# Self-attention by heads: three banks per kind of product, the split of the maxima on GpSimd, and their turn as one product and one DMA

### What is the reference?

```python
def _mha(x, w_qkv, w_o):
    qkv = x @ w_qkv
    q, k, v = heads(split(qkv, 3))
    q, k = _rope(q, cos, sin), _rope(k, cos, sin)
    scores = einsum('bhqd,bhkd->bhqk', q, k) / sqrt(HD)
    scores = where(causal, scores, -inf)
    attn = softmax(scores, axis=-1)
    y = einsum('bhqk,bhkd->bhqd', attn, v)
    return y.transpose(0, 2, 1, 3).reshape(b, s, d) @ w_o
```

### Which lines change?

- Each kind of score product gets three banks instead of two. The two `sums` banks become two halves of one bank, and the two banks of the turned maxima become one.
- The five operations on VectorE that split the maxima into bf16 parts move to GpSimd, where they share the list with the issues of the stores. VectorE keeps the reductions and one minimum.
- The parts lie as 24 columns side by side, so the turn is one product with 24 weight columns in place of eight with 3. ScalarE copies 24 x 128 numbers instead of 3 x 1024, into a tile of its own, and a DMA issued by SyncE lays them in three rows of QS. `probabilities` wait for that DMA. SyncE's list takes these DMAs and the loads of the heads together.
- Places in the step move: the turn from 0.2 to 0.26; the probabilities of a unit from 1.5 to 2.5 steps after its start to 1.75 to 2.75; the sums from two clusters at 2.7 and 3.2 to four between 3.06 and 3.69; the copy of the sums from 3.4 to 3.76.

```diff
 first_slot = [8 * t if t < 4 else 32 + 4 * (t - 4) for t in range(TPB)]
-BY_QUERY, BY_KEY, SUMS, MAXIMA = 0, 2, 4, 6
+BY_QUERY, BY_KEY, SUMS, MAXIMA = 0, 3, 6, 7
 STACK = len(PART_PAIRS) * HD
...
     todo.sort()
-    half = [x for x in todo if x[0] < 4]
-    return [half, todo[len(half):]]
+    return [[x for x in todo if lo <= x[0] < lo + 2] for lo in (0, 2, 4)] + [[x for x in todo if x[0] >= 6]]
 clusters = summands()
...
 def exp_turns(s):
 
-    return ([(s - 2, i, (i + .5) / n2 - .5) for i in range(n2 // 2, n2) if 2 <= s < U + 2] +
-            [(s - 1, i, (i + .5) / n2 + .5) for i in range(n2 // 2) if 1 <= s < U + 1])
+    turns = [((i + .5) / n2 + 1.75, i) for i in range(n2)]
+    return [(s - int(at_), i, at_ - int(at_)) for at_, i in turns if 0 <= s - int(at_) < U]
 
...
     def tmp(nm_, shape, dt=F32):
...
     PT = [tmp(f"PT{i}", [P, 48, P]) for i in range(2)]
-    part_max = tmp("part_max", [P, 2 * TPB])
+    part_max2 = tmp("part_max", [P, B, 2 * TPB])
     rest = tmp("rest", [P, 2, TPB])
-    N3 = tmp("N3", [P, B, TPB, 3], BF16)
+    N3 = tmp("N3", [P, B, 3 * TPB], BF16)
+    turned = tmp("turned", [3 * TPB, B, P], BF16)
     SB = [tmp(f"SB{i}", [SR, QW]) for i in range(2)]
...
         @block.sync
         def _(sp):
-            for h in range(2, H):
-                if h >= 3:
-
-                    sp.wait_ge(by_key_out, at(by_key_out, 2 * (h - 2) * n2))
-                for load in stack_load(h, QS, KS):
-                    load(sp)
+            for s in range(1, U + 1):
+                h, b = (s - 1) // B, (s - 1) % B
+                sp.wait_ge(max_copied, at(max_copied, s))
+                sp.dma_start(QS[h % 3][MAX, b * S:(b + 1) * S], turned[:, b, :]).then_inc(max_stacked[b], 16)
+                h = s // 2 + 1
+                if s % 2 == 0 and h < H:
+                    if h >= 3:
+
+                        sp.wait_ge(by_key_out, at(by_key_out, 2 * (h - 2) * n2))
+                    for load in stack_load(h, QS, KS):
+                        load(sp)
 
         @block.tensor
         def _(pe):
...
                 m = u * n1 + i
-                if m >= 2:
-                    pe.wait_ge(max_found, at(max_found, m - 1))
+                if m >= 3:
+                    pe.wait_ge(max_found, at(max_found, m - 2))
                 col = 0
...
                     diagonal = k0 + n == (j + 1) * P
-                    ins = nc.tensor.matmul(ps[:, BY_QUERY + m % 2, col:col + n], q[0:STACK, b * S + j * P:b * S + (j + 1) * P],
+                    ins = nc.tensor.matmul(ps[:, BY_QUERY + m % 3, col:col + n], q[0:STACK, b * S + j * P:b * S + (j + 1) * P],
                                            k[0:STACK, b * S + k0:b * S + k0 + n], start=True, stop=not diagonal)
                     if diagonal:
-                        ins = nc.tensor.matmul(ps[:, BY_QUERY + m % 2, col + n - P:col + n], identb[:, :], causal, start=False, stop=True)
+                        ins = nc.tensor.matmul(ps[:, BY_QUERY + m % 3, col + n - P:col + n], identb[:, :], causal, start=False, stop=True)
                     col += n
...
             def turn_maxima(u):
                 pe.wait_ge(split_ready, at(split_ready, u + 1))
-                for j in range(TPB):
-                    ins = nc.tensor.matmul(ps[MAX, MAXIMA + j // 4, (j % 4) * P:(j % 4 + 1) * P], N3[:, u % B, j, :], identb[:, :],
-                                           start=True, stop=True)
-                ins.then_inc(max_turned, 1)
+                b = u % B
+                if u >= 1:
+                    pe.wait_ge(max_copied, at(max_copied, u))
+                nc.tensor.matmul(ps[0:3 * TPB, MAXIMA, b * P:(b + 1) * P], N3[:, b, :], identb[:, :],
+                                 start=True, stop=True).then_inc(max_turned, 1)
 
             def probabilities(u, i):
...
                 if i == 0:
-                    pe.wait_ge(max_stacked, at(max_stacked, u + 1))
+                    pe.wait_ge(max_stacked[b], at(max_stacked[b], 16 * (u // B + 1)))
                 m = u * n2 + i
-                if m >= 2:
-                    pe.wait_ge(exp_made, at(exp_made, m - 1))
+                if m >= 3:
+                    pe.wait_ge(exp_made, at(exp_made, m - 2))
                 t, q0, q1 = by_key[i]
-                bank = ps[:, BY_KEY + m % 2, :]
+                bank = ps[:, BY_KEY + m % 3, :]
                 ins = nc.tensor.matmul(bank[:, 0:(q1 - q0) * P], KS[h % 3][0:STACK + 3, b * S + t * P:b * S + (t + 1) * P],
...
                     pe.wait_ge(exp_made, at(exp_made, (u + 1) * n2))
-                    if u >= 2:
-                        pe.wait_ge(sums_copied, at(sums_copied, u - 1))
+                    if u >= 1:
+                        pe.wait_ge(sums_copied, at(sums_copied, u))
                 for done, g, t, n in clusters[i]:
                     at_slot = first_slot[t] + (2 * g if t < 4 else g) + (1 if t < 4 and n == 1 else 0)
-                    ins = nc.tensor.matmul(ps[32 * g:32 * g + VW, SUMS + b, (2 - n) * P:2 * P], V[:, b * TPB + t, h, :],
+                    ins = nc.tensor.matmul(ps[32 * g:32 * g + VW, SUMS, b * QW + (2 - n) * P:(b + 1) * QW], V[:, b * TPB + t, h, :],
                                            PT[b][:, at_slot:at_slot + n, :].rearrange("p c q -> p (c q)"),
...
                 ops = [(maxima, s, i, (i + .5) / n1) for i in range(n1) if s < U]
-                ops += [(turn_maxima, s - 1, None, .2)] if 1 <= s <= U else []
+                ops += [(turn_maxima, s - 1, None, .26)] if 1 <= s <= U else []
                 ops += [(probabilities, u, i, at_) for u, i, at_ in exp_turns(s)]
-                ops += [(sums, s - 2, 0, .7)] if 2 <= s < U + 2 else []
-                ops += [(sums, s - 3, 1, .2)] if 3 <= s < U + 3 else []
+                ops += [(sums, s - 3, i, .06 + .21 * i) for i in range(4) if 3 <= s < U + 3]
                 for op, u, i, _ in sorted(ops, key=lambda o: o[3]):
...
         @block.vector
         def _(dve):
-            for i in range(2):
-                nc.vector.memset(ps[:, SUMS + i, 0:QW], 0.0)
+            nc.vector.memset(ps[:, SUMS, :], 0.0)
             for u in range(U):
                 b = u % B
+                part_max = part_max2[:, b, :]
+                if u >= 2:
+                    dve.wait_ge(split_ready, at(split_ready, u - 1))
                 for i, blocks in enumerate(by_query):
...
                     nc.vector.tensor_reduce(part_max[:, to:to + 12 * (nb - 1) + 1:12],
-                                            ps[:, BY_QUERY + m % 2, 0:n].rearrange("p (c n) -> p c n", c=nb),
+                                            ps[:, BY_QUERY + m % 3, 0:n].rearrange("p (c n) -> p c n", c=nb),
                                             AX_X, ALU.max, negate=True).then_inc(max_found, 1)
                 dve.wait_ge(max_found, at(max_found, (u + 1) * n1))
-                m = 5 * u + 1
-                nc.vector.tensor_tensor(part_max[:, 4:TPB], part_max[:, 4:TPB], part_max[:, TPB + 4:2 * TPB], ALU.min).then_inc(max_step, 1)
-                dve.wait_ge(max_step, at(max_step, m))
-
-                nc.vector.tensor_copy(N3[:, b, :, 0], part_max[:, 0:TPB]).then_inc(max_step, 1)
-                dve.wait_ge(max_step, at(max_step, m + 1))
-                nc.vector.tensor_tensor(rest[:, 0, :], part_max[:, 0:TPB], N3[:, b, :, 0], ALU.subtract).then_inc(max_step, 1)
-                dve.wait_ge(max_step, at(max_step, m + 2))
-                nc.vector.tensor_copy(N3[:, b, :, 1], rest[:, 0, :]).then_inc(max_step, 1)
-                dve.wait_ge(max_step, at(max_step, m + 3))
-                nc.vector.tensor_tensor(rest[:, 1, :], rest[:, 0, :], N3[:, b, :, 1], ALU.subtract).then_inc(max_step, 1)
-                dve.wait_ge(max_step, at(max_step, m + 4))
-                nc.vector.tensor_copy(N3[:, b, :, 2], rest[:, 1, :]).then_inc(split_ready, 1)
+                nc.vector.tensor_tensor(part_max[:, 4:TPB], part_max[:, 4:TPB], part_max[:, TPB + 4:2 * TPB], ALU.min).then_inc(max_whole, 1)
 
         @block.scalar
         def _(act):
...
                     act.wait_ge(result_stored[b], at(result_stored[b], 16 * 5 * (u // B)))
-                nc.scalar.copy(SB[b][:, :], ps[0:SR, SUMS + b, 0:QW]).then_inc(sums_copied, 1)
+                nc.scalar.copy(SB[b][:, :], ps[0:SR, SUMS, b * QW:(b + 1) * QW]).then_inc(sums_copied, 1)
 
             def copy_maxima(u):
-                h, b = u // B, u % B
+                b = u % B
                 act.wait_ge(max_turned, at(max_turned, u + 1))
-                nc.scalar.copy(QS[h % 3][MAX, b * S:(b + 1) * S],
-                               ps[MAX, MAXIMA:MAXIMA + 2, :].rearrange("p n q -> p (n q)")).then_inc(max_stacked, 1)
+                if u >= 2:
+
+                    act.wait_ge(max_stacked[b], at(max_stacked[b], 16 * (u // B)))
+                nc.scalar.copy(turned[:, b, :], ps[0:3 * TPB, MAXIMA, b * P:(b + 1) * P]).then_inc(max_copied, 1)
 
             def exponential(u, i):
...
```

(38 more changed lines are left out.)

### What does the profiler show before the change?

The page is one execution under the profiler, slowest core; times in us unless marked ns, Lnnn a source line. Parts: engine busy times, 40 slices in busy tenths (PEclk is TensorE's granted clock), DMA queues, the critical chain, the costliest instruction groups (busy, mean ns, idle before and its releaser), DMA issues. The chain is left out here.

```text
span 2766.7 us, 40380 instructions
## 1 busy us (share of the span) xinstructions
PE 1959.1 (71%) x12717; PEld 1407.8 (51%) x12717; DVE 1172.8 (42%) x3387; ACT 845.8 (31%) x2452; POOL 709.2 (26%) x1241
## 2 busy tenths in 40 slices
PE   4975899939994978888636750001499994997796
PEld 3324899934453534444526720000499992454696
DVE  3565111144664766666352259821411114465111
ACT  2531111111772346666300121121111111675131
POOL 0120222211550012222102337631022221453121
PEclk8986899977996989999858975555599996898698
DMA  4112999930001222121016622100399972000595
GB/s 145 27 35 77 348 325 326 325 104 0 13 14 39 74 72 48 43 44 29 21 59 228 228 83 44 22 6 1 129 362 323 329 261 87 7 14 20 208 347 201
DMA packets 245908, 350.48 MB, mean 127 GB/s; under 512 B 34199, under 2 KB 197432, under 8 KB 244949
## 3 DMA queue, kind: packets, MB, share of 16 engines
q1 hardware_dynamic: 226645, 311.05, 34.7%
q0 software_dynamic: 18784, 36.08, 3.8%
q10 hardware_dynamic: 320, 1.44, 0.3%
HBM read 290.25 MB, written 47.22 MB: 122 GB/s over the span
## 5 line engine op out<-in xcount | busy, mean ns | idle before, releaser
L1069 PEld LDWEIGHTS banks<-e_xt,w 128*128 128x128 f32 x3488 | 415.3, 195 | 7.2 <-issue 1.4
L1069 PE MATMUL banks<-e_xt,w 128*128 128x128 f32 x3488 | 416.0, 278 | 1.1 <-DMA w<-in_L_ffn_w_dram 1.1
L1082 PE MATMUL banks<-w,XN 128*128 128x256 f32 x1744 | 396.1, 379 | 0.0
L1082 PEld LDWEIGHTS banks<-w,XN 128*128 128x128 f32 x1744 | 322.2, 190 | 39.0
L1121 ACT ACTIVATE XN<-banks 128x512 f32<-128x512 f32 x180 | 107.5, 597 | 654.4 <-PE banks L1069 654.4
L1042 POOL DMA_INDIRECT expert_results<-XN,dest x121 | 119.1, 984 | 588.0 <-DVE XN L1160 480.8
L1902 DVE TENSOR_REDUCE s_part_max<-banks 128x1 f32<-128x512 f32 (+1 forms) x320 | 190.8, 634 | 103.3 <-PE banks L1838 58.0
L1038 POOL DMA_INDIRECT XN<-expert_rows,source x121 | 117.6, 972 | 388.1 <-POOLq L765 218.6
L1943 ACT ACTIVATE s_PT<-banks 128x512 f32<-128x512 f32 (+3 forms) x384 | 173.9, 491 | 122.6 <-PE banks L1861 103.6
L2314 PE MATMUL banks<-t_CRP,XT 128*128 128x256 bf16 x48 | 9.1, 316 | 270.2 <-DVE XT L2399 270.2
L1147 DVE COPY e_xt<-banks 128x128 f32<-128x128 f32 x194 | 47.4, 286 | 351.0 <-PE banks L1060 351.0
(11 more groups left out here) (426 smaller groups left out, 3590.8 us busy)
## 6 DMA issues: line engine op xcount, KB each, us to landing
w<-in_L_ffn_w_dram SPq DMA_DIRECT2D x156, 1024.0 KB, 7.7
w<-in_L_ffn_W_dram SPq DMA_DIRECT2D x38, 1024.0 KB, 9.1
w<-in_L_ffn_w_dram SPq DMA_DIRECT2D x48, 512.0 KB, 4.9
expert_rows<-XN SPq DMA_DIRECT2D x5, 2048.0 KB, 8.3
XN<-expert_results SPq DMA_DIRECT2D x16, 512.0 KB, 6.5
XT<-expert_results SPq DMA_DIRECT2D x12, 512.0 KB, 8.1
s_QS<-q_parts SPq DMA_DIRECT2D x96, 64.0 KB, 2.9
s_KS<-k_parts SPq DMA_DIRECT2D x96, 64.0 KB, 3.0
```

Of the source, the lines that this page charges most:

```text
L1069: ins = nc.tensor.matmul(ps[:, H_OUT + par * 2 + f // 4, f % 4 * P:(f % 4 + 1) * P], w1[:, u, k, f * P:(f + 1) * P], xt[:, par, k, :], sta ...
L1082: ins = nc.tensor.matmul(ps[:, Y_OUT[par], 0:D], hT[:, par, f, :], w2[:, u, f, :], start=(f == 0), stop=(f == fc - 1))
```

### How fast was the old version?

| what | value |
|---|---|
| time, median of 3 runs | 2771.23 us (2770.02 to 2774.86) |
| the profiled execution: time, span | 2768.5 us, 2766.7 us |
| first and last `maxima` product of the loop begin at | 981.7 us, 1310.5 us |
| first and last `copy_maxima` begin at | 991.5 us, 1316.1 us |
| last store of the loop is issued at | 1331.3 us |
| TensorE, VectorE, ScalarE, GpSimd busy from 980 to 1332 us | 287.36, 221.26, 212.33, 83.46 us |

### What did the forecast say?

No engine is full; TensorE, with the most work, stands still 1.79 us per step in waits. Terms of about -1.45 us per step give -46 us over 32 steps, +5 for the pipeline: about 40 us less, 2731 us, between 2708 and 2755.

### What happened to the run time?

Run time went down by 3.0%.

The changed kernel takes 2689.7 us (median of 4 runs, 2683.54 to 2692.29) against 2773.0 us of the kernel before on the same chip: ratio 0.9697, with a 95% interval of 0.9677 to 0.9718. The gain of 83.3 us is twice the forecast 42, and the time lies under the range.

The account below looks back on a forecast made before the run.

Parts of the forecast that it names:

- The wait for the copied maxima vanishes: TensorE's wait for the copy of the maxima into QS, 1.2 us per step, goes: -1.2 x 0.8 per step.
- The turn, from eight products to one: On TensorE the turn falls from 0.62 us to about 0.1; -0.2 us per step for what isn't already overlapped.
- The third bank: Halves TensorE's wait for exponentials that free the score banks, 1.4 us per step; -0.5 us after overlap.
- The split on GpSimd: Five dependent GpSimd operations take some 1.3 to 1.5 us, hardly shorter than on VectorE; +0.2 us per step for a later split.
- the wait for the split staying: TensorE's wait for the split maxima, 20.2 us over the loop or 0.6 per step, stays.
- A pipeline half a step longer: The loop's software pipeline becomes about half a step longer, adding 5 us once against the gain over 32 steps.
- A floor of 8.1 us by TensorE's busy time: TensorE's busy work alone would allow a step of 8.66 - 0.5 = 8.1 us; the forecast step was 9.0.
- The strongest way to a slower kernel: Copy, DMA and semaphores exceed half a step, or GpSimd's chain comes late: 0.5 us more per step, about 2790 us; slower 0.06.

### Why was the prediction wrong, and where it was right?

The time was forecast as 2731 us and came out as 2689.7, from 2773.0: the direction was right, the size was half of what came. The main cause is that TensorE, whose list is worked in order, no longer stands before products that aren't ready: in a stretch of 150 us in the middle of the loop it is busy for 98.4% where it had been for 83.0%, and a step fell from 10.47 to 7.96 us. Of these 2.51 us, 1.65 are less standing still (1.78 us per step before, 0.13 after) and 0.86 less busy time (8.69 and 7.83 us). The greatest single part came with the places in the list, among them the distance between the turn of the maxima and the probabilities: with the places alone moved, on the kernel before, the time fell by 33.1 us. With that distance halved in the changed kernel, by setting all that stands behind the turn a quarter of a step earlier, it rose by 48.6 us, and TensorE stood still for 1.14 us per step until the rows had landed. The smaller turn with its smaller copy is nearly as large a part, 28.6 us.

The forecast was a sum of terms per step. A chain of kernels prices them: the kernel before, a step of 10.47 us; with the places moved, 9.34; the changed kernel with two banks and the old turn and copy, 9.17; with two banks alone, 8.17; the changed kernel, 7.96.

- **The wait for the copied maxima vanishes, -1.0 us per step. Right.** In the kernel before, a product stood still for 1.09 us in each step behind that copy; with the places alone moved it no longer did, and the step went from 10.47 to 9.34 us. These -1.13 us also hold the products' wait for the split, 0.39 us, which went as well, and a wait for exponentials that grew from 0.28 to 0.53 us.
- **The turn, from eight products to one, was put at -0.2 us, as most of it was taken as overlapped, and its smaller copy had no term of its own: it counted as gone once its wait was gone. This is the step that failed.** With the old turn and copy put back into the changed kernel with two banks, a step went from 8.17 to 9.17 us and the time up by 28.6 us: the two are worth -1.0 us, five times the term. By the trace 0.49 us of that are TensorE's busy time, as in a step that TensorE nearly fills there is little left to overlap with, and 0.51 us are standing still: the copy also stands in ScalarE's list ahead of exponentials, and a product that needs the bank of one of them waits 0.53 us in each step. A copy longer by 0.81 us, alone, cost 7.1 us; it held ScalarE for 0.60 us of the old copy's 0.88, and the product waited 0.23 us.
- **The third bank, -0.5 us. Right in kind, too large.** With two banks in the changed kernel the time was 2699.9 us, 10.2 us more, 0.21 us per step. The term was half of a wait for exponentials of 1.4 us per step, less some overlap. But 1.09 us of that wait were the standstill behind the copy over again, and only 0.28 us were left.
- **The split on GpSimd, +0.2 us, with the wait for the split staying. The size is near, the wait didn't stay.** Put back on VectorE the split gave 2682.2 us and a step of 7.77 us, 0.19 us shorter. The intervals overlap, so this can't be told from zero for certain; the move to GpSimd isn't what made the kernel faster. GpSimd's five operations took 1.25 us, a little under the 1.3 to 1.5 forecast, VectorE's 1.05. The products' wait for the split fell from 12.7 us over the loop to 1.8; with the places alone moved, and the split on VectorE, it was 0.2 us.
- **A pipeline half a step longer, +5 us. Wrong.** Beside its 31 steps the loop took 349.6 - 324.6 = 25.0 us before and 268.3 - 246.7 = 21.6 us after: the ends are more steps, but of shorter ones.
- **A floor of 8.1 us by TensorE's busy time.** The loop went under it, at 7.96 us. Busy time isn't a fixed amount of work: 8.69 us per step before (0.830 x 10.47, with seven products more), 8.07 with two banks and 7.83 with three, the last two for the same products. The Trainium skill says in Perfetto Trace Analysis, Identifying the Most-Contended Engine, that matmul busy share is a poor measure of the distance to the limit, because pipelined products look smaller in the trace; this trace agrees that the measure is poor, by the 8.07 and 7.83 us.

The strongest way to a slower kernel, that copy and DMA take longer than the distance, did not come about: the way from the turn to the first probabilities took 3.2 us in the run with half the distance, and half a step of 7.96 us is 4.0. It is real for a shorter distance, as the run with half of it shows. Of that way 1.98 us lie between the DMA's issue and the product that needs it. The Trainium skill (DMA: Bandwidth & Descriptors, Anatomy of one DMA — SWDGE (gpsimd) path) gives about 2.0 us as the fixed part of a transfer that GpSimd issues; the number here, for 6 KB issued by SyncE, is near it.

Three things stay open. How much of the 33.1 us belongs to the distance and how much to the other places that moved with it was not tried. That the 28.6 us of the turn are some 16 us of ScalarE's copy and some 12 us of seven products is an estimate from the traces, from 31 steps with 0.53 us of waiting and 0.39 us of products; no run put back one of the two in full. And the 10.9 us between the places alone and the old turn with two banks may belong to GpSimd's split or to the sums' shared bank; that the split back on VectorE cost nothing in the changed kernel speaks against the split.

### What carries over to other kernels?

In a software pipeline with fixed lists, put the distance between an operation and its user at the measured length of everything between them, queueing included, before adding buffers: here the places alone gave 33 us and the third banks 10. Add up what the products of the limiting engine stand still, and compare the sum with the engine's idle time, before giving each wait a term: here a load and its product named one standstill of 1.09 us twice. When the sum of the removable waits would fill the limiting engine, stop weighting each wait by its overlap, and count the small products on that engine and the operations ahead of its suppliers at their full price: here they came to 1.0 us per step, not 0.2. The limiting engine's busy time per step is no floor as long as it has gaps.

### What did the runs show of the hardware?

A 128x8 subtraction took 0.201 us on GpSimd and 0.167 us on VectorE (in the kernel before), so at this size the two are near each other. A DMA of 6 KB from one SBUF tile to three rows of another, with an issue of 0.71 us, cost the waiting product 1.98 us from the issue on where a quarter of a step lay between, and TensorE stood still for 1.14 us per step; where half a step lay between, its products waited 0.3 us in the whole loop. ScalarE's copy of 3x1024 from PSUM took 1.005 us and that of 24x128 took 0.239 us. TensorE's granted clock stayed at 1.00, the higher of its two levels, in the measured stretch, also when its busy share rose from 83% to 98%.
